# Exact gates with one lane a partition: products on ScalarE, their errors on GpSimd

## The edit

The layout is turned: a partition holds one (token group of 256, indexer head, lane), so the 32 terms of one lane are 32 steps over 256 columns, and a term's weight is one scalar per partition. ACT makes the product and the four products of halves (activation Copy with a scale per partition). POOL adds the four up to the error and splits off the lower halves of x, 512 columns at a time. DVE splits off the upper halves by a bit mask, 512 columns at a time, and does the 8 steps of addition for all 31 terms. x is loaded a second time in that layout (`x_lane`, 4 MB in 5 pieces, ahead of the other loads). PE turns the finished sums back by two transposes, with two copies by DVE. `rotate(0)` moves ahead of the tail. `split` in the tail has 2 steps where it had 4.

```diff
+        LANES, TERMS, CHUNK = 4, C // 4, 2
+        CHUNKS, COLS = TERMS // CHUNK, 2 * P
+        CHUNK_RING, TERM_RING = 8, 4
+        PIECES = [range(0, 1), range(1, 2), range(2, 4), range(4, 8), range(8, CHUNKS)]
...
+                    if not general:
+                        sp.dma_start(w_lane[:, 0, :], a["w_lane"]).then_inc(gate_inputs, 16)
+                        for piece, ks in enumerate(PIECES):
+                            sp.dma_start(x_lane[:, ks.start:ks.stop, :],
+                                         a["x_lane"][:, ks.start:ks.stop, :]).then_inc(lane_loaded[piece], 16)
                     sp.dma_start(x1, a["x"].rearrange("(n p) c -> p n c", p=P)).then_inc(x_loaded, 16)
...
+                def turn_sums():
+
+                    pe.wait_ge(sums_done, 1)
+                    for half_ in range(2):
+                        nc.tensor.transpose(p_turn[:, half_ * P:(half_ + 1) * P], chain[:, 3, half_ * P:(half_ + 1) * P],
+                                            ident[:, :]).then_inc(sums_turned, 1)
...
+                def exact_terms():
...
+                    for j in range(TERMS):
...
+                        if j > TERM_RING:
+                            act.wait_ge(exact_step, chained(j - TERM_RING))
+                            act.wait_ge(errors_made, j - TERM_RING)
+                        made = nc.scalar.activation(whole[:, j % TERM_RING, :] if j else beside[0],
+                                                    term_of(x_lane, j), ACT.Copy, scale=w_all[:, w])
+                        if j:
+                            act.wait_ge(high_made, k + 1)
+                            for m, w_ in enumerate((w_high, w_low)):
+                                nc.scalar.activation(terms[:, j % TERM_RING, m, :], term_of(x_high, j), ACT.Copy,
+                                                     scale=w_[:, w])
+                            act.wait_ge(low_made, k + 1)
+                            for m, w_ in enumerate((w_high, w_low)):
+                                made = nc.scalar.activation(terms[:, j % TERM_RING, 2 + m, :], term_of(x_low, j), ACT.Copy,
+                                                            scale=w_[:, w])
+                        made.then_inc(terms_made, 1)
...
+                def exact_errors():
+
+                    for k in range(3):
+                        lower_half(k)
+                    for j in range(1, TERMS):
+                        r = j % TERM_RING
+                        pool.wait_ge(terms_made, j + 1)
...
+                        nc.gpsimd.tensor_tensor(error_tmp, terms[:, r, 0, :], whole[:, r, :], ALU.subtract).then_inc(error_step, 1)
+                        pool.wait_ge(error_step, first + 1)
+                        nc.gpsimd.tensor_tensor(error_tmp, error_tmp, terms[:, r, 1, :], ALU.add).then_inc(error_step, 1)
+                        pool.wait_ge(error_step, first + 2)
+                        nc.gpsimd.tensor_tensor(error_tmp, error_tmp, terms[:, r, 2, :], ALU.add).then_inc(error_step, 1)
+                        pool.wait_ge(error_step, first + 3)
+                        nc.gpsimd.tensor_tensor(error[:, r, :], error_tmp, terms[:, r, 3, :], ALU.add).then_inc(errors_made, 1)
+                        if j % 2 and 3 <= (j + 5) // 2 < CHUNKS:
+                            lower_half((j + 5) // 2)
...
-                    for j in range(C // 4):
-                        if j == 0:
-                            xs, ws = lane_factors(0)
-                            tt(s_, xs[0], ws[0], ALU.mult)
-                        elif j not in POOL_PRODUCTS:
-                            exact_product(tt, p_, e_, t1, t2, t3, *lane_factors(j))
-                            add_once_rounded(s_, p_, e_, t1, t2, t3, t4)
+                    dve.wait_ge(gate_inputs, 16)
+                    split(w_lane[:, 1, :], w_lane[:, 2, :], w_lane[:, 0, :])
+                    for k in range(5):
+                        upper_half(k)
...
+                    dve.wait_ge(terms_made, 1)
+                    for j in range(1, TERMS):
+                        p_, e_ = whole[:, j % TERM_RING, :], error[:, j % TERM_RING, :]
+                        dve.wait_ge(terms_made, j + 1)
+                        tt(t1, s_, p_, ALU.add)
+                        tt(t2, t1, s_, ALU.subtract)
+                        tt(t3, t1, t2, ALU.subtract)
+                        tt(t4, p_, t2, ALU.subtract, back=2)
+                        tt(v, s_, t3, ALU.subtract, back=2)
+                        tt(v, v, t4, ALU.add)
+                        dve.wait_ge(errors_made, j)
+                        tt(v, v, e_, ALU.add)
+                        if j < TERMS - 1:
+                            tt(s_, t1, v, ALU.add)
...
+                        if j % 2 == 0 and 5 <= (j + 8) // 2 < CHUNKS:
+                            upper_half((j + 8) // 2)
+                    dve.wait_ge(loaded, WEIGHTS)
+                    rotate(0)
+                    for half_ in range(2):
+                        dve.wait_ge(sums_turned, 2)
...
-                        split(hx, lx, x_, t1)
-                        split(hy, ly, y_, t1)
+                        split(hx, lx, x_)
+                        split(hy, ly, y_)
```

More of the change, by code:

```diff
@@ new lines, in build @@
+        CHUNK_RING, TERM_RING = 8, 4
+        HIGH_BITS = -(1 << 12)
+        PIECES = [range(0, 1), range(1, 2), range(2, 4), range(4, 8), range(8, CHUNKS)]
+        x_lane = turned_probs[:, :, :, :].rearrange("p b h t -> p (b h t)").rearrange("p (k c) -> p k c", k=CHUNKS)
+        halves = k_rows[:, :, :].rearrange("p h t -> p (h t)").bitcast(F32).rearrange(
+            "p (a r c) -> p a r c", a=2, r=CHUNK_RING)
+        x_high, x_low = halves[:, 0, :, :], halves[:, 1, :, :]
+        terms = scored[:, :, :].rearrange("p v t -> p (v t)")[:, 0:4 * TERM_RING * COLS].rearrange(
+            "p (r m c) -> p r m c", r=TERM_RING, m=4)
@@ new lines, in build @@
+        sums = soft_probs[:, :, :].rearrange("p a t -> p (a t)").rearrange("p (m c) -> p m c", c=COLS)
+        whole, error, chain = sums[:, 0:TERM_RING, :], sums[:, TERM_RING:2 * TERM_RING, :], sums[:, 2 * TERM_RING:, :]
+        error_tmps = [left[:, m * COLS:(m + 1) * COLS] for m in range(2)]
+        beside = [keys[:, 0, m * COLS:(m + 1) * COLS] for m in range(3)]
+        lanes = left[:, 2 * COLS:3 * COLS]
+        lane_pairs = left[:, 3 * COLS:4 * COLS].rearrange("p (m n h) -> p m n h", m=4, n=N)
@@ new lines, in build, with term_of, piece_of, chained @@
+        w_lane = sb("w_lane", [P, 3, TERMS])
+        gate_tmp = scored[:, :, :].rearrange("p v t -> p (v t)")[:, 0:16 * (N * IH + H)].rearrange(
+            "p (m n) -> p m n", m=16)
+        def term_of(x_, j):
+            k = j // CHUNK
+            at = j % CHUNK * COLS
+            return (x_[:, k, :] if x_ is x_lane else x_[:, k % CHUNK_RING, :])[:, at:at + COLS]
+        def piece_of(k):
+            return next(i for i, ks in enumerate(PIECES) if k in ks)
+        def chained(j):
+            return 2 + 8 * j
@@ L291, in build @@
         loaded, const_made, exact_step = sem("weights_loaded"), sem("const_made"), sem("exact_step")
-        product_step, gate_inputs = sem("product_step"), sem("gate_inputs")
+        gate_inputs, exact_made = sem("gate_inputs"), sem("exact_made")
+        lane_loaded = [sem(f"lane_loaded{k}") for k in range(len(PIECES))]
+        high_made, low_made = sem("high_made"), sem("low_made")
+        terms_made, error_step, errors_made = sem("terms_made"), sem("error_step"), sem("errors_made")
+        sums_done, sums_turned = sem("sums_done"), sem("sums_turned")
         val_cleared = sem("val_cleared")
@@ L307, in build @@
         end_step, end_root, end_made = sem("end_step"), sem("end_root"), sem("end_made")
-        def lane_factors(j):
-            return ([v[:, :, 4 * j:4 * j + 4].unsqueeze(2).to_broadcast([P, N, IH, 4]) for v in (x1, x_high, x_low)],
-                    [v[:, :, 4 * j:4 * j + 4].unsqueeze(1).to_broadcast([P, N, IH, 4]) for v in (wi, wi_high, wi_low)])
         def exact_product(tt, p_, e_, t1, t2, t3, xs, ys):
@@ L385, in attention @@
             block = attention_stage.enter_context(nc.Block())
-            WEIGHTS = 16 * 10
+            WEIGHTS = 16 * 11
             @block.sync
@@ L411, in _ @@
                 with where_needed(sp, general):
+                    if not general:
[3 more added lines that the diff above has]
+                                         a["x_lane"][:, ks.start:ks.stop, :]).then_inc(lane_loaded[piece], 16)
                     sp.dma_start(x1, a["x"].rearrange("(n p) c -> p n c", p=P)).then_inc(x_loaded, 16)
                     if not general:
-                        for dst, name in ((wi, "wi"), (head_bias[:], "head_bias")):
-                            sp.dma_start(dst, a[name]).then_inc(gate_inputs, 16)
-                        for dst, name in ((w_rot[:], "w_rot"),
+                        for dst, name in ((head_bias[:], "head_bias"), (w_rot[:], "w_rot"),
```

(103 more changed lines are left out.)

## The computation

```python
w = jax.nn.sigmoid(x @ W_Iw)                    # x (2, 1024, 128), W_Iw (128, 4)
match_gate = jax.nn.sigmoid(match_logits)
imp = jnp.transpose(w, (0, 2, 1))[..., None] * match_gate
imp = jnp.repeat(imp, H // IH, axis=1)
imp = imp * jax.nn.sigmoid(head_bias)[None, :, None, None]
...
sel_scores = jnp.where(causal[None, None], imp, -jnp.inf)
_, top_idx = jax.lax.top_k(sel_scores, k_limit)
```

## Where the time went without the edit

| | |
|---|---|
| time, median of 3 | 1535.75 us (1534.66 to 1536.13) |
| profiled execution: its time, its span | 1544.35 us, 1542.6 us |
| busy over the span | DVE 1320.2 us (86%), POOL 1028.5 (67%), ACT 916.2 (59%), PE 876.6 (57%) |
| 10 to 30 us: busy | DVE 13.80, POOL 10.54, ACT 0; DMA 111 GB/s |
| 60 to 220 us: busy | DVE 154.0, POOL 104.8, ACT 0, PE 0.48 |
| 230 to 240 us: busy | DVE 9.48, POOL 0 |
| 400 to 800 us: busy | DVE 379.73, POOL 316.65, ACT 318.97, PE 285.97 |

### One profiled run, no edit

How to read it: one execution, slowest core, us unless ns; L and a number is a source line. 1 busy time by engine, 2 the same in 40 slices (tenths; PEclk the granted TensorE clock), 3 DMA queues, 4 the chain that set the end, 5 groups by cost and what they waited for, 6 DMA issues and landing times. The chain is left out here.

```text
span 1542.6 us, 18561 instructions
## 1 busy us (share of the span) xinstructions
PE 876.6 (57%) x4850; PEld 480.9 (31%) x4850; DVE 1320.2 (86%) x2672; ACT 916.2 (59%) x1577; POOL 1028.5 (67%) x1765
## 2 busy tenths in 40 slices
PE   0000001667776777767766767776776667655194
PEld 0000000323333443434334333343433333334183
DVE  5999997789999999999997888999999999993233
ACT  0000000677877878878686778787878787873032
POOL 5955741567767778889794557677768887850426
PEclk9999999955555555565566555555556655566567
DMA  5000000100000000000000000000000000001321
GB/s 111 0 0 0 0 0 4 25 15 14 7 9 15 0 15 1 5 10 1 1 0 16 16 13 15 14 1 14 1 11 1 11 1 1 1 1 51 91 67 47
DMA packets 44051, 23.36 MB, mean 15 GB/s; under 512 B 28804, under 2 KB 42507, under 8 KB 43810
## 3 DMA queue, kind: packets, MB, share of 16 engines
q1 hardware_dynamic: 42498, 19.98, 5.2%
q0 software_dynamic: 1440, 2.12, 0.4%
HBM read 11.74 MB, written 4.90 MB: 11 GB/s over the span
## 5 line engine op out<-in xcount | busy, mean ns | idle before, releaser
L705 POOL TENSOR_SCALAR scored<-keys,indexer_gate,head_gate 128x256 f32<-128x256 f32 (+1 forms) x640 | 435.5, 690 | 3.5 <-ACT side L626 1.5
L512 PE MATMUL p_turn<-ident,soft_probs 128*128 128x128 f32 x1152 | 290.2, 407 | 222.7 <-ACT soft_probs L644 219.6
L705 POOL TENSOR_SCALAR keys<-keys 128x256 f32<-128x256 f32 (+1 forms) x480 | 238.4, 516 | 252.0 <-ACT keys L591 205.2
L952 DVE TENSOR_TENSOR_SCAN side<-side,places,ties 128x128 bf16<-128x128 bf16 (+7 forms) x256 | 372.5, 1455 | 20.6 <-ACT ties L636 19.6
L512 PEld LDWEIGHTS p_turn<-ident,soft_probs 128*128 128x128 f32 x1152 | 197.1, 204 | 346.2 <-ACT soft_probs L644 342.6
L644 ACT ACTIVATE soft_probs<-soft_probs,neg_max 128x128 f32<-128x128 f32 (+7 forms) x256 | 199.9, 781 | 47.9 <-DVE neg_max L1076 47.1
L498 PE MATMUL p_max<-k_rows,q_stack 48*128 48x512 bf16 (+3 forms) x384 | 154.8, 467 | 108.9 <-DVE neg_max L1076 97.3
L636 ACT ACTIVATE ties<-side,tie_bias 128x128 bf16<-128x128 bf16 (+7 forms) x256 | 199.2, 778 | 8.3
L1076 DVE CUSTOM_DVE_ANT_0 soft_probs<-p_max,side 128x128 f32<-128x128 f32 (+7 forms) x256 | 189.2, 739 | 15.2 <-PE p_max L501 14.3
L626 ACT ACTIVATE side<-scored,top_scored 128x128 bf16<-128x128 f32 (+7 forms) x256 | 196.4, 767 | 1.4 <-DVE top_scored L904 1.3
L976 DVE TENSOR_TENSOR turned_probs<-turned_probs 128x256 f32<-128x256 f32 (+2 forms) x311 | 166.0, 555 | 6.7
(11 more groups left out here) (180 smaller groups left out, 1385.3 us busy)
## 6 DMA issues: line engine op xcount, KB each, us to landing
k_rows<-in_w SPq DMA_DIRECT2D x29, 128.0 KB, 2.1
q_stack<-parts SPq DMA_DIRECT2D x96, 32.0 KB
k_rows<-parts SPq DMA_DIRECT2D x96, 32.0 KB
rope<-in_rope SPq DMA_DIRECT2D x16, 128.0 KB, 2.5
spots<-blank SPq DMA_DIRECT2D x1, 1885.0 KB, 12.8
turned_probs<-in_w SPq DMA_DIRECT2D x1, 1792.0 KB, 7.3
scored<-spots SPq DMA_DIRECT2D x3, 520.0 KB, 5.4
out<-soft_probs,scored POOLq DMA_INDIRECT x29
```

What stands on the lines that cost most here:

```text
L512: last = nc.tensor.transpose(p_turn[:, at:at + P], soft_probs[:, m % SOFT_RING, j * P:(j + 1) * P], ident[:, :])
L705: last = nc.gpsimd.tensor_scalar(out_[:, c:d], in_[:, c:d], s1, s2, op0=op0, op1=op1)
L952: nc.vector.tensor_tensor_scan(s, s, ties[:, m % TIE_RING, 0:length], places[:, hh:hh + 1], ALU.add, ALU.add).then_inc(counted, 1)
```

## A guess before measuring

The prediction took DVE's chain alone to bound the time before the attention: the loop ending near 189 instead of 243 us saves 54, overlap 8, less 2 for transposes, 60 us off 1535.75, so 1476 us, between 1462 and 1492.

## Timing with the edit

Faster: a run takes 3.9% less time than it did.

| | median us | lowest to highest | ratio to before, 95% interval |
|---|---|---|---|
| before | 1535.94 (4 runs) | 1534.66 to 1543.17 | |
| changed | 1476.72 (4 runs) | 1472.86 to 1483.7 | 0.961 [0.9558, 0.9663] |

The changed kernel is 59.2 us faster. The predicted time was 1476 us, between 1462 and 1492.

The account below looks back on a forecast made before the run.

Parts of the forecast that it names:

- The sum: Whole kernel: 54 us from the loop's earlier end, plus 8, minus 2, makes 60 us off 1535.75.
- DVE sets the pace, and POOL halves it: Loop over terms: DVE needs 5.7 us a term, POOL 4.3; DVE loses half of the time both run, 58 to 67 us.
- The check that led to it: Old loop: 347 DVE steps x 0.43 = 149 us, plus half of 180 POOL steps x 0.83, 75 us, together 224.
- the simpler rule: Loop over terms: DVE loses half of the time in which both DVE and POOL run.
- the removed steps would bring less than their count suggests: Loop over terms: DVE keeps 248 of 347 steps but loses more to POOL; the loop takes 173 to 182 us.
- The start of the loop: Loop over terms: cannot start before 2 MB of the new layout are there, at about 12 us.
- The tail: Behind the loop: two transposes and copies add 2 us, the shorter splits give back 2.
- The overlap of the first tile's preparation: Tail: early `rotate(0)` lets PE, ACT and POOL prepare the first tile, saving the 6.2 us wait and some 2 us of transfers.
- the attention is unchanged: Attention after the tail: the attention itself is unchanged.
- The strongest way to the other side: Loop: POOL's waits bring a step to 1.5 us, 7.6 us a term; loop ends near 250, time about 1541; slower 0.03.

## Afterwards

### Why the prediction was right

**The main cause.** The change was forecast at 1476 us and measured at 1476.72, 59.2 us faster. It takes the exact products off the two engines that hold each other up, DVE and POOL, and gives them to ACT, which stood idle and slows neither (inside ACT's instructions a DVE step took its usual 0.42 us, a POOL step its usual 0.72). POOL keeps only the four steps that add up a product's error, and the splits. The loop over terms is bound by DVE: its own steps, and the time for which POOL's instructions stop them. It fell from 223.7 to 179.3 us.

The prices beside an idle POOL are read from the starts of terms. In the kernel before (a term that POOL made, then a term's product on DVE with its additions), in the changed kernel, and in the changed kernel without POOL's four steps:

```profile
225.93 0.42 DVE L976 TENSOR_TENSOR turned_probs<-turned_probs,soft_probs 128x256 f32<-128x256 f32 x1
229.43 0.43 DVE L976 TENSOR_TENSOR turned_probs<-turned_probs,soft_probs 128x256 f32<-128x256 f32 x1
232.85 0.42 DVE L976 TENSOR_TENSOR turned_probs<-scored,turned_probs 128x256 f32<-128x256 f32 x1
239.61 0.43 DVE L976 TENSOR_TENSOR turned_probs<-turned_probs,soft_probs 128x256 f32<-128x256 f32 x1
```

```profile
183.57 0.43 DVE L1034 TENSOR_TENSOR soft_probs<-keys,soft_probs 128x256 f32<-128x256 f32 x1
187.14 0.43 DVE L1034 TENSOR_TENSOR soft_probs<-keys,soft_probs 128x256 f32<-128x256 f32 x1
```

```profile
127.06 0.43 DVE L1015 TENSOR_TENSOR soft_probs<-keys,soft_probs 128x256 f32<-128x256 f32 x1
130.56 0.43 DVE L1015 TENSOR_TENSOR soft_probs<-keys,soft_probs 128x256 f32<-128x256 f32 x1
```

A term's additions take 3.42 to 3.50 us before and 3.57 after, since each term now waits for two signals of other engines and not for one or none. A product's nine steps take 3.26 us (6.76 with the additions). The budget:

| us | before | changed |
|---|---|---|
| additions, 31 terms | 107.5 | 110.7 |
| products on DVE, 11 x 3.26, and the first term | 36.3 | 0 |
| waits for POOL's products (5.8 and 1.4 in the trace) | 7.2 | 0 |
| masks of x, and POOL's splits (from the run without POOL's four error steps: 121.3 - 31 x 3.50) | 0 | 12.8 |
| the rest: POOL's steps | 72.7 (171 steps beside DVE) | 55.8 (124 steps) |
| loop | 223.7 | 179.3 |

So 36 us are the products that DVE no longer makes and 7 the waits. What POOL and the splitting cost fell by only 4 us (72.7 against 68.6), although POOL now serves all 31 terms and not 20, and the additions cost 3 more. That POOL serves them at no more cost is ACT's part: had POOL made all 31 products in nine steps, at 0.86 us from start to start it would need 31 x 9 x 0.86 = 240 us (an estimate, not run), more than the old loop. The last row but one is what is left over, in both columns (POOL's first product, nine steps of its 180, falls into the first wait), but two runs bear on its price. With POOL's four error steps a term left out the loop took 121.3 us, 58.0 less, although DVE did the same 248 addition steps. With 11 products given back to DVE it took 195.2 us, 15.9 more, and the budget gives 110.7 + 11 x 3.34 + 12.8 + 80 x 0.45 = 196.2 (in that kernel a product took 3.34 us).

Around the loop, 8.0 us come from its earlier start and 7.0 from the overlap behind the tail; the tail itself costs 0.8. Together with the loop's 44.4 that is 58.6 us, and 60.8 with the 2.2 us by which the attention was shorter.

**That the forecast met the time to 1 us is luck.** Four runs of the changed kernel lay between 1472.86 and 1483.7 us, and on the chip of the experiments the two medians, 1543.3 and 1479.46 us, differ by 63.8 us and not by 59.2. The sum was also not added up right: it takes off 2 us for the transposes, though the 2 us that the shorter splits give back are named just before; with both it is 62 us and not 60.

**That DVE sets the pace, and POOL halves it** was right. A pair of steps took 0.76 to 0.88 us alone and 1.7 us beside POOL in both kernels. The size held as well: 58 to 67 us for POOL and 6 for the masks were forecast, 64 to 73 together, and 68.6 measured. The check that led to it, 149 + 75 = 224 us for the old loop, was less good than it looks. It leaves out the 7.2 us of waiting for POOL, and a price of 0.43 us for a DVE step, where DVE's steps alone come to 143.8 us in all, makes up for most of that. What happens is not a halving but a stop: a step of 0.42 us that began inside a POOL instruction of 1.38 us took 1.37 us. The Trainium skill says so too, in SBUF — State Buffer, section "SBUF: two separate sides": the port pair that VectorE and GpSimd share is "an exclusive lock, not a bandwidth split", taken among others by a VectorE instruction with two SBUF inputs against a GpSimd instruction that reads SBUF. The trace agrees with these 1.37 us. The runs put a POOL step at 0.43 to 0.45 us of DVE's time, about half of the 0.86 us from one POOL step to the next. So where steps of nearly equal length alternate, a stop and a halving come to nearly the same, and the simpler rule held.

**That the removed steps would bring less than their count suggests** was right. Giving 11 products back cost 15.9 us and not the 36.7 us of their steps, since POOL then has 44 steps fewer.

**The start of the loop** was put at 12 us, by the rate of the first loads (1.3 MB at 8.38 us; the row cited for it has the time and not the bytes). It was 11.30 us, after a wait for the fourth piece of x, and 8.0 us earlier than before. The end was put at 189 and came at 190.6. ACT, put at some 2 us a term, made a term's five activations in 2.0.

**The tail** was forecast unchanged: two us for the transposes, two given back by the shorter splits. It took 19.4 us against 18.6. One part was missing: while the other engines prepare the first tile, the small steps of the tail took 1.6 us longer (17.9 us against 16.3 with the preparation put back behind the tail). The slow ones lie beside POOL's work, such as a copy of 128x16 that took 0.67 us and not 0.17.

**The overlap of the first tile's preparation** was forecast at 6.2 us and 2 more. The end of the tail and the first work of the attention moved together by 7.0 us. With the step put back behind the tail alone, the first work came 5.3 us later and the stage after it took 3.5 us longer than in the base run, 8.8 us together. The base is the changed kernel run again beside it, 1479.46 us. The median of the kernel with the step put back was 1503.94 us, though, 24.5 above; in its trace 20.9 us of the difference lie in the expert products at the end, where PE's clock stayed at 0.50 for some 50 us.

**That the attention is unchanged**, but for the 2 us that the forecast counts to the overlap, held: 964.8 against 967.0 us. What was not forecast is the end. The expert products, bound by PE, took 44.5 us in one trace of the changed kernel and 54.6 us in that of the kernel before, as PE's granted clock came back from 0.50 to 1.00 after some 5 or some 25 us. That is 10 us of the 71.3 by which the two profiles differ, and that stage does the same work in both. That the change itself makes the clock return earlier is not excluded: both traces of the changed kernel had it early. Against it speaks that three altered forms of the changed kernel took 54.7, 54.8 and 65.4 us there, as long as the kernel before or longer. The medians differ by 59.2 and 63.8 us in the two sets of runs, the stages that the change touches by 58.6 to 60.8.

**The strongest way to the other side**, POOL as the pace-maker through waits that bring a step to 1.5 us, did not come: its steps started 0.86 to 0.99 us apart within a term, waits included, and POOL stood 43.5 us waiting for ACT's terms. The time given for it, 1541 us, does not follow from its terms either. A loop that ends near 250 us, 7 later than before, and the 6 us that the forecast gains behind it make about 1537; the overlap was left out.

### What to carry to other kernels

Count a GpSimd instruction that reads SBUF as DVE time when DVE runs two-input steps on SBUF and sets the pace: here a POOL step of 256 columns cost DVE's chain 0.43 us in one kernel and 0.45 in the other, as much as a DVE step itself (0.34 to 0.46 us from start to start). Moving such a step from DVE to POOL would then have brought nothing here; moving it from either to ACT brings about its whole price, as long as ACT has time, as it had here, and the operation can be written with a scale per partition, if need be by turning the layout. And before a span is compared with another, compare the stage that PE binds, with its granted clock: traces of kernels with the same work there differed by 10 to 21 us.

### What the runs showed of the hardware that was not expected

- A DVE instruction with one input was stopped as well. The mask of the weights, 32 columns, took 1.71 us while POOL filled `values` (timeline of the changed kernel). In four other traces it started 2.45 to 2.61 us into the span and took 1.57 to 1.74 us, so that it always ended at 4.18 or 4.19 us, just behind POOL's end at 4.15 or 4.16:

```profile
2.14 2.02 POOL L884 MEMSET values<- 128x2304 f32 x1
2.48 1.71 DVE L1039 TENSOR_SCALAR w_lane<-w_lane 128x32 int32<-128x32 int32 x1 [1.01 <-DMA w_lane<-in_w_lane]
```

- One wide POOL instruction can cost DVE as much as two narrow ones: 512 columns in one cost a DVE step 0.95 us (1.37 for 0.42), 256 columns cost it about 0.42 (0.83 to 0.86 for 0.42).
- A wait for another engine's signal cost DVE 0.07 us a step even where the signal had long come. The step behind it started 0.53 us after the one before and not 0.46, and a term took 3.57 us and not 3.50 (POOL idle both times). For 31 terms that is 2.2 us.
- With this counted, a POOL step cost DVE nearly the same in both kernels, 72.7 / 171 = 0.43 us and 55.8 / 124 = 0.45 us for the same 256 columns. In the old loop seven of nine POOL steps wait only for the last but one, in the new one each waits for the one before; whether the difference left over comes from that was not tried.
- The time at which PE's clock returns in the expert products moved between runs by more than the change's smaller parts are worth: from first to last matmul with `b2` 44.5, 44.5, 54.6, 54.7, 54.8 and 65.4 us in six traces with the same products.
